# Probabilities transposed by DMA from SBUF to SBUF instead of by TensorE and ScalarE

### What is the reference?

```python
x = x + 0.5 * ffn(layernorm(x))        # FFN with 8 experts, one chosen per row
x = x + attn(layernorm(x))             # the part that is changed
x = x + 0.5 * ffn(layernorm(x))

def attn(x):                           # D 1024, 16 heads of 64
    q, k, v = rope(x @ Wq), rope(x @ Wk), x @ Wv
    scores = q @ k.T / 8 + band        # keys at distance of at most 128
    return (softmax(scores) @ v) @ Wout + bout
def ffn(h):
    e = argmax(h @ gate_w.T)           # per row
    return h + expert_w[e] @ h
```

### What does the change do?

The six transposes of a pair, and ScalarE's copy, become one DMA with `transpose=True`, issued by SyncE, from `pp` to `pT`. `pp` gets 3 buffers and `pT` 4 (2 each before), and the rows for the layer norm 3 (4 before), to make room in SBUF. The multiplication with the values moves from pair j-1 to pair j-2 in slot j; its output alternates between two PSUM banks (one of them was `p_t`). The output projection, with what follows it, comes one slot later. The row loads and stores that SyncE issued, and ten early loads of expert weights (11 before), are issued by ScalarE in its own order of work.

```diff
 def wout_slot(n):
-    return MAIN0 + 8 * (n + 1) + 2
+    return MAIN0 + 8 * (n + 1) + 3
...
-LN_AT = [-4, -3, -2, -1, 2, 4, 6, 8] + ...
+LN_AT = [-4, -3, -2, 0, 2, 4, 6, 8] + ...
...
-        p_t = ps.enter_context(nc.psum_tensor("p_t", [128, 1024], BF16))
-        p_o = ps.enter_context(nc.psum_tensor("p_o", [128, 512], F32))
+        p_o = [ps.enter_context(nc.psum_tensor(f"p_o{i}", [128, 512], F32)) for i in range(2)]
...
+    def turned(j):
+        return s_pt[j % 4], 16 * (j // 4 + 1)
...
-        def turn_p(j):
-            t.wait_ge(s_ex, 2 * j + 2)
-            if j:
-                t.wait_ge(s_ptev, j)
-            for i in range(6):
-                mm = t.transpose(p_t[:, i * 128:(i + 1) * 128],
-                                 pp[j % 2][:, i * 128:(i + 1) * 128], idb[:])
-            mm.then_inc(s_tr, 1)
...
         def weigh(j):
-            t.wait_ge(s_ptev, j + 1)
+            t.wait_ge(*turned(j))
             og = 3 * n + hp // 3
-            if hp % 3 == 0 and og:
-                t.wait_ge(s_on, og)
+            if hp % 3 == 0 and og >= 2:
+                t.wait_ge(s_on, og - 1)
...
-            if 0 <= j < NP:
-                turn_p(j)
-            if 0 <= j - 1 < NP:
-                weigh(j - 1)
+            if 0 <= j - 2 < NP:
+                weigh(j - 2)
...
         def exps(j):
-            if j >= 2:
-                s.wait_ge(s_tr, j - 1)
+            if j >= 3:
+                s.wait_ge(*turned(j - 3))
...
-        def lift_p(j):
-            s.wait_ge(s_tr, j + 1)
-            if j >= 2:
-                s.wait_ge(s_pv, j - 1)
-            s.copy(pT[j % 2][:], p_t[:, 0:768]).then_inc(s_ptev, 1)
...
+            if u in load_at:
+                load_n(load_at[u])
+            if u in loadx1_at:
+                load_x1(loadx1_at[u])
+            if u in store2_at:
+                store_x2(store2_at[u])
...
+            if 0 <= u - (MAIN0 + 111) < EARLY:
+                load_w1(s, u - (MAIN0 + 111))
...
+        for j in range(NP):
+            p.wait_ge(s_ex, 2 * j + 2)
+            if j >= 4:
+                p.wait_ge(s_pv, j - 3)
+            p.dma_start(pT[j % 4][:].rearrange("p (i q) -> p i q", q=128), pp[j % 3][:],
+                        transpose=True).then_inc(s_pt[j % 4], 16)
```

More of the change, by code:

```diff
@@ L109, in span_of @@
     return (CHUNKS if key[0] == "k" else QRANGE)[key[1]]
-LN_AT = [-4, -3, -2, -1, 2, 4, 6, 8] + [MAIN0 + s for s in (8, 13, 18, 23, 30, 37, 45, 53, 66, 76)]
+LN_AT = [-4, -3, -2, 0, 2, 4, 6, 8] + [MAIN0 + s for s in (8, 13, 18, 23, 30, 37, 45, 53, 66, 76)]
 LN_SLOT = {u: t for t, u in enumerate(LN_AT)}
@@ L184, in build_program @@
     s_rp = ring("ld_rope", 2)
-    s_lx = ring("ld_x1n", 4)
+    s_lx = ring("ld_x1n", 3)
     s_x1b = ring("ld_x1", 2)
@@ L230, in build_program @@
     s_ex = sem("exps")
-    s_tr = sem("p_transposed")
-    s_ptev = sem("p_evicted")
+    s_pt = ring("p_transposed", 4)
     s_pv = sem("pv")
@@ L277, in build_program @@
     xnT = [at(f"xnT{i}", 49152 + i * 8192, [128, KC * 512], BF16) for i in range(2)]
[L278 to L282, removed]
+    lx = [at(f"lx{i}", 65536 + i * 4096, [128, D], F32) for i in range(3)]
+    rc = [at(f"rc{i}", 77824 + i * 1024, [128, 512], BF16) for i in range(2)]
+    rsn = [at(f"rsn{i}", 79872 + i * 1024, [128, 512], BF16) for i in range(2)]
+    raw = [at(f"raw{i}", 81920 + i * 1024, [128, 512], BF16) for i in range(4)]
+    t1 = [at(f"t1_{i}", 86016 + i * 1024, [128, 512], BF16) for i in range(3)]
     kk = at("kk", 93184, [128, KC * 1536], BF16)
@@ L287, in build_program @@
     lb = [at(f"lb{i}", 171328 + i * 2048, [128, D], BF16) for i in range(2)]
-    pp = [at(f"pp{i}", 175424 + i * 1536, [128, 768], BF16) for i in range(2)]
-    pT = [at(f"pT{i}", 178496 + i * 1536, [128, 768], BF16) for i in range(2)]
+    pp = [at(f"pp{i}", o, [128, 768], BF16) for i, o in enumerate((175424, 176960, 89088))]
+    pT = [at(f"pT{i}", o, [128, 768], BF16) for i, o in enumerate((178496, 180032, 90624))]
     oo = at("oo", 181568, [128, D], BF16)
@@ L325, in build_program @@
     eof = keep("eof", 25, I32, 4)
+    pT.append(keep("pT3", 768, BF16, 2))
     mxn = keep("mxn", 4, F32, 4)
@@ L353, in build_program, with load_w1 @@
     nb_all = 5
+    EARLY = 10
+    def turned(j):
+        return s_pt[j % 4], 16 * (j // 4 + 1)
+    def load_w1(eng, i):
+        h, k = i // KC, i % KC
+        eng.dma_start(w_k[h][k][:], wbf_d[h, k]).then_inc(s_w1, 16)
     def dense_ready(key):
@@ L516, in weigh @@
                 for i in range(3):
-                    mm = t.matmul(p_o[:, ((hp % 3) * 2 + h) * 65:((hp % 3) * 2 + h + 1) * 65],
-                                  pT[j % 2][:, (h * 3 + i) * 128:(h * 3 + i + 1) * 128],
+                    mm = t.matmul(p_o[og % 2][:, ((hp % 3) * 2 + h) * 65:((hp % 3) * 2 + h + 1) * 65],
+                                  pT[j % 4][:, (h * 3 + i) * 128:(h * 3 + i + 1) * 128],
                                   vv4[:, (qt - 1 + i) % 10, 2 * hp + h, :],
@@ L820, in norm_o @@
                 v.wait_ge(s_tb, TB_ORD[("ot", n - 1)] + 1)
-            o3 = p_o[:, 0:m * 65].rearrange("p (h c) -> p h c", c=65)
+            o3 = p_o[(3 * n + hp // 3) % 2][:, 0:m * 65].rearrange("p (h c) -> p h c", c=65)
             v.wait_ge(s_on, 3 * n + hp // 3)
@@ L888, in vector_program @@
                 x = stat1_at[u]
-                v.wait_ge(s_lx[x % 4], 16 * (x // 4 + 1))
+                v.wait_ge(s_lx[x % 3], 16 * (x // 3 + 1))
                 settled()
@@ L892, in vector_program @@
                     v.wait_ge(s_mv, x)
-                stats(lx[x % 4], mv[:, 2 * x:2 * x + 2]).then_inc(s_mv, 1)
+                stats(lx[x % 3], mv[:, 2 * x:2 * x + 2]).then_inc(s_mv, 1)
             if u in shift1_at:
@@ L899, in vector_program @@
                 rotate(key)
-            if 0 <= j - 1 < NP:
-                norm_o(j - 1)
+            if 0 <= j - 2 < NP:
+                norm_o(j - 2)
         v.wait_ge(s_axev, len(AX_ORD))
@@ L971, in exps @@
                 s.wait_ge(s_mx, 2 * j + h + 1)
-                s.activation(pp[j % 2][:, h * 384:(h + 1) * 384],
+                s.activation(pp[j % 3][:, h * 384:(h + 1) * 384],
                              p_s[:, h * 512: h * 512 + 384], AF.Exp,
                              bias=mxn[:, i:i + 1], scale=-1.0).then_inc(s_ex, 1)
-        def lift_p(j):
-            s.wait_ge(s_tr, j + 1)
-            if j >= 2:
-                s.wait_ge(s_pv, j - 1)
-            s.copy(pT[j % 2][:], p_t[:, 0:768]).then_inc(s_ptev, 1)
         def lift_raw(key):
@@ L1020, in norm1, with load_n, load_x1, store_x2 @@
                 s.wait_ge(s_tb, TB_ORD[("ln", x - 2)] + 1)
-            s.activation(lb[x % 2][:], lx[x % 4][:], AF.Identity, bias=nbt[:, x:x + 1],
+            s.activation(lb[x % 2][:], lx[x % 3][:], AF.Identity, bias=nbt[:, x:x + 1],
                          scale=rst[:, x:x + 1]).then_inc(s_nm, 1)
+        def load_n(x):
+            if x >= 3:
+                s.wait_ge(s_nm, x - 2)
+            s.dma_start(lx[x % 3][:], x1_d[x * 128:(x + 1) * 128, :]).then_inc(s_lx[x % 3], 16)
+        def load_x1(n):
+            if n >= 2:
+                s.wait_ge(s_x2st[n % 2], 16 * (n // 2))
+                s.wait_ge(s_ax, AX_ORD[("gt", n - 2, 1)] + 1)
+            s.dma_start(x2[n % 2][:], x1_d[(n + 1) * 128:(n + 2) * 128, :]
+                        ).then_inc(s_x1b[n % 2], 16)
+        def store_x2(n):
+            for h in range(2):
+                s.wait_ge(*dense_ready(("wo", n, h)))
+            s.dma_start(x2_d[n * 128:(n + 1) * 128, :], x2[n % 2][:]).then_inc(s_x2st[n % 2], 16)
+        load_at = {max(LN_AT[x] - 6, LN_AT[x - 3] - 1 if x >= 3 else -14): x for x in range(18)}
+        loadx1_at = {wout_slot(n) - 4: n for n in range(16)}
+        store2_at = {wout_slot(n) + 2: n for n in range(16)}
         rstd1_at = {LN_AT[x] - 4: x for x in range(18)}
@@ L1042, in scalar_program @@
                 norm1(norm1_at[u])
-            if 0 <= j < NP:
-                lift_p(j)
+            if u in load_at:
[4 more added lines that the diff above has]
+                store_x2(store2_at[u])
+            if u == MAIN0 + 111:
+                s.wait_ge(s_wcv, 16 * 2 * KC)
+                s.wait_ge(s_ro, len(R_ORD))
+                s.wait_ge(s_dn, max(D_ORD[k] for k in D_ORD if k[0] != "wo") + 1)
+                s.wait_ge(s_nm, 18)
+            if 0 <= u - (MAIN0 + 111) < EARLY:
+                load_w1(s, u - (MAIN0 + 111))
         s.drain().then_inc(s_bar, 1)
@@ L1205, in sync_program @@
         p.wait_ge(s_bar, nb_all)
[L1208 to L1247, removed]
+        for j in range(NP):
[4 more added lines that the diff above has]
+                        transpose=True).then_inc(s_pt[j % 4], 16)
         p.drain().then_inc(s_bar, 1)
         p.wait_ge(s_bar, 2 * nb_all)
-        for i in range(early, 2 * KC):
-            load_w1(i)
+        for i in range(EARLY, 2 * KC):
+            load_w1(p, i)
     pad = keep("pad", 8, F32, 4)
```

### Where does the old version spend its time?

How to read it: one execution, slowest core, us unless ns; L and a number is a source line. 1 busy time by engine, 2 the same in 40 slices (tenths; PEclk the granted TensorE clock), 3 DMA queues, 4 the chain that set the end, 5 groups by cost and what they waited for, 6 DMA issues and landing times.

```text
span 966.3 us, 18280 instructions; the slowest of 8 cores (956.2 to 966.3 us)
## 1 busy us (share of the span) xinstructions
PE 709.7 (73%) x4968; PEld 400.8 (41%) x5048; DVE 527.0 (55%) x1377; ACT 477.0 (49%) x782; POOL 324.0 (34%) x317
## 2 busy tenths in 40 slices
PE   5830057999235787889898888889888788419996
PEld 2110023554022344455555555555566555215553
DVE  0032126777142475667667666665667544357783
ACT  0000035465053255667677756676575656126662
POOL 1043023876400343222323312222122101356874
PEclk9965568999668999999999998999999866659999
DMA  8999993653699722649677692211011493274641
GB/s 268 247 180 170 192 195 114 222 189 128 142 221 208 122 45 44 132 92 139 132 132 110 132 156 52 67 44 45 7 45 46 145 329 137 97 275 139 205 164 61
DMA packets 33677, 134.60 MB, mean 139 GB/s; under 512 B 7216, under 2 KB 8880, under 8 KB 28336
## 3 DMA queue, kind: packets, MB, share of 16 engines
q0 software_dynamic: 22784, 79.62, 41.5%
q1 hardware_dynamic: 10800, 53.82, 16.8%
HBM read 157.95 MB, written 50.33 MB: 216 GB/s over the span
## 4 chain that ended last, share of the span: by engine, by line
PE 52%; DMA 16%; DVE 13%; issue 10%; ACT 4%; POOL 2%; another core or an unknown queue 1%; DVEq 1%; SPq 0%; ACTq 0%; POOLq 0%
PE big L397 13%; PE p_d L558 11%; DMA xs<-x,idx 7%; PE p_d L543 6%; PE p_d L534 4%; DMA xtg<-xt 4%; DVE raw L859 3%; PE p_a L598 3%; DMA lx<-x 3%; PE p_t L500 2%; PE big L461 2%; DMA x<-x 2%; PE p_s L488 2%; ACT pp L972 2%; DVE p_s L809 2%
## 5 line engine op out<-in xcount | busy, mean ns | idle before, releaser
L1158 POOL TENSOR_TENSOR t<-raw,rc 128x512 bf16<-128x512 bf16 (+2 forms) x80 | 81.2, 1017 | 376.9 <-ACT raw L992 361.5
L972 ACT ACTIVATE pp<-p_s,mxn 128x384 bf16<-128x384 f32 x256 | 139.4, 584 | 92.4 <-DVE mxn L809 90.8
L397 PE MATMUL big<-w,xTs 128*128 x745 | 180.3, 393 | 3.6 <-ACT xTs L945 1.1
L809 DVE CUSTOM_DVE_ANT_0 p_s<-p_s,msk 128x384 f32<-128x384 f32 x256 | 137.5, 578 | 39.0 <-PE p_s L488 38.2
L980 ACT COPY pT<-p_t 128x768 bf16<-128x768 bf16 x128 | 102.6, 802 | 54.7 <-PE p_t L500 51.6
L397 PEld LDWEIGHTS big<-w,xTs 128*128 128x128 bf16 x768 | 75.5, 100 | 88.2 <-issue 12.8
L859 DVE TENSOR_TENSOR raw<-p_a,rsn 128x512 bf16<-128x512 f32 (+2 forms) x80 | 48.6, 608 | 81.0 <-PE p_a L569 80.4
L769 DVE SCALAR_TENSOR_TENSOR xs<-big,xs 128x512 f32<-128x512 f32 x96 | 64.8, 689 | 34.3 <-PE big L397 32.8
L920 ACT ACTIVATE lnv<-smv,epsc 128x1 f32<-128x1 f32 x48 | 14.2, 295 | 138.4 <-DVE smv L734 138.3
L413 PE MATMUL ptx<-idb,xn 128*128 128x128 bf16 x384 | 32.1, 232 | 68.2 <-ACT xn L936 68.2
L1078 POOL TENSOR_SCALAR xs<-xs,sat,sbt 128x1024 f32<-128x1024 f32 x48 | 57.4, 1196 | 54.2 <-ACT xn L936 52.3
(11 more groups left out here) (117 smaller groups left out, 1098.8 us busy)
## 6 DMA issues: line engine op xcount, KB each, us to landing
w<-wexp POOLq DMA_DIRECT2D x16, 1024.0 KB, 43.5
wexp_bf<-wexp POOLq DMA_DIRECT2D x16, 1024.0 KB, 12.2
w<-wexp_bf SPq DMA_DIRECT2D x16, 1024.0 KB, 15.4
xtg<-xt SPq DMA_DIRECT2D x5, 2048.0 KB, 18.2
lx<-x SPq DMA_DIRECT2D x18, 512.0 KB, 9.8
x<-x SPq DMA_DIRECT2D x16, 512.0 KB, 5.9
x2d<-x SPq DMA_DIRECT2D x16, 512.0 KB, 3.2
wv<-wqkv POOLq DMA_DIRECT2D x1, 2048.0 KB, 24.9
```

The costliest lines, as they stand in the source:

```text
L397: mm = t.matmul(dst, lhsT, w_k[p][k][:, bass.ds(v, 512)], start=k == 0, stop=k == KC - 1)
L809: v.tensor_tensor_reduce(sc, sc, edge, 1.0, -NEG, ALU.add, ALU.min, mxn[:, i:i + 1]).then_inc(s_mx, 1)
L972: s.activation(pp[j % 2][:, h * 384:(h + 1) * 384], p_s[:, h * 512: h * 512 + 384], AF.Exp, bias=mxn[:, i:i + 1], scale=-1.0).then_inc(s_e ...
L1158: g.tensor_tensor(t1[i % 3][:, 0:m * 128], raw[i % 4][:, 0:m * 128], rc[c % 2][:, f0:f0 + m * 128], ALU.mult).then_inc(s_t1, 1)
```

### How long did it take before?

| | |
|---|---|
| median of 3 runs | 973.52 us (973.41 to 1003.33) |
| the profiled execution, its own time | 967.85 us |
| its span (core 6, the slowest; cores 956.2 to 966.3) | 966.3 us |
| PE busy, over the span | 709.7 us, 73% |
| DVE busy | 527.0 us, 55% |
| ACT busy | 477.0 us, 49% |
| POOL busy | 324.0 us, 34% |
| chain that ended last | PE 52%, DMA 16%, DVE 13%, issue 10%, ACT 4% |

### What did the forecast say?

The prediction took TensorE to limit attention, busy 71.19 of 80 us. From 973.5 us it took off 69.7 for transposes, added 20 for loop and clock and 7 for small terms: 931 us, between 900 and 1005 us.

### What happened to the run time?

The edit cost 12.8% of the run time.

The changed kernel takes 1097.73 us (median of 4 runs, 1090.28 to 1105.88), the kernel before 974.26 us: a ratio of 1.128, 95% interval 1.123 to 1.133. The profiled execution took 1098.91 us, its span 1097.1 us on core 4; the other cores lie between 1053.4 and 1092.3 us, a spread of 44 us, where before it was 10 us. Some executions of any kernel here run several per cent longer, with a lower granted clock on one die; the medians count them, the ratios do not, and where only one undisturbed run of the kernel before was at hand no ratio is given.

A forecast was written before the change was run, and what follows sets the result against it.

The forecast's parts named there:

- The price of a transpose: In attention slots, each transposing DMA was put at 4 to 5 us, hidden within about 8 us at slots of 3 us.
- The other side that was named: Transposes on one queue set the slot: 4.5 us for each of 128, about 1085 us; slower by over 2% had 0.25.
- What was said in passing: Converting weights on the same DMA engines makes the queue of transposes likelier to set the slot in the first half; no size.
- What TensorE gives back: In attention's 128 slots, six transposes fewer each take 69.7 us off TensorE; 20 us of it does not come back.
- the loop of scores, maximum and exponentials: With one scores buffer, slots with little dense work can't shrink below 2.62 us; 20 us together with the clock.
- the clock: Where the loop sets attention's pace, TensorE's busy share falls and part of its granted clock may go; within the 20 us.
- The small terms: Shorter ring of row buffers, row loads queued behind ScalarE's work and later last slots add 7 us together.

### Why was the prediction wrong?

The prediction was 931 us, faster, with a range to 1005 us; the kernel took 1097.7 us, 12.8% slower. The main cause of the measured outcome: a transposing DMA is held behind transfers of 1 MB on the shared DMA engines, and ScalarE's exponentials and TensorE's products with the values wait for it. With the transposes alone put back on TensorE the kernel took 1012.2 us, 85.6 us less; against the kernel before, timed beside each, the loss was 4.6% in place of 12.8%. On core 4 a transpose landed in 2.8 us (median) in the calm pairs (63 to 111, with few large transfers), and in 18.9 us beside the early loads of expert weights (the last 16 pairs). With the conversion of weights (16 pieces of 1 MB beside the first 64 pairs) left out, these pairs went from 309.8 to 252.9 us, where with the transposes alone put back they took 272.1 us; with the early loads moved behind attention the last 16 went from 87.7 to 52.1 us. The times of sets of pairs are means of the 8 cores.

- **The price of a transpose (the step that failed).** It was put at 4 to 5 us, from a row load of 512 KB, and called hidden, since an exponential waits only for the transpose of three pairs before, about 8 us. As a typical value that was even high: 2.8 us. But a typical value doesn't decide where each transfer has a deadline; the longest ones do. In the first 64 pairs of core 4 the maximum was 33.7 us, and ten exponentials waited 59.6 us in all. The profile before held the warning, in its chain of waits (start, length, what):

```profile
783.42 21.71 DMA x<-x
```

  This is a row load, 5.9 us at the median, that met the early weight loads. It delayed rows that the slots hardly waited for: the last 16 pairs took 52.2 us there, and 52.1 us in the changed kernel with no weight loads beside them. The transposes made a DMA something that every slot waits for twice, once in the exponentials and once in the products.

- **The other side that was named.** 1085 us was forecast for a queue on which each transpose takes 4.5 us, slot after slot, against 3.6 us for a slot before. The measured slots of the kernel before were 3.84 us (487.2 us for 127), and with that the same sum gives 973.5 + 128 * 0.66 = 1058 us. That 1085 came near was luck, for the mechanism was another: one transpose takes SyncE 1.21 us to issue, and with the same queue and no conversion 63 slots took 252.9 us, 4.0 us each, as before the change. What was said in passing, that the conversion makes it likelier in the first half, was the larger part; the early weight loads near the end, 35.5 us, were not named at all. They are ten pieces of 1 MB close together, issued by ScalarE.

- **What TensorE gives back.** 69.7 us were taken off and 20 us put back for the loop of scores, maximum and exponentials and for the clock. That was too much gained. Where no big transfer disturbs, little came back: in pairs 63 to 111 TensorE worked 138.8 in place of 154.0 us and ScalarE 79.7 in place of 115.9 us, and the stretch took 177.4 in place of 180.5 us. With the conversion left out of both kernels, pairs 0 to 111 took 252.9 + 173.7 in place of 254.4 + 179.6 us, 7.4 us less for some 60 us of TensorE's transposes (0.54 us in each of 111 slots, by the 69.7 us over 128). Part of the 69.7 us was never TensorE's to give: groups of matmuls overlap in this profile, so in the calm pairs the group of transposes counted 25.7 us, and without it TensorE was busy only 15.2 us less. The wait of TensorE's scores for the exponentials rose from 5.3 to 17.3 us in the calm pairs, and ScalarE, without its copy, waited 71.1 us for the maxima in place of 33.2 us. By these waits, a TensorE that is busy 89% of a stretch of attention (71.2 of 80 us) did not mean that TensorE's work alone set the slot, but its work and the handovers between engines that follow each other in a slot. This is read from the waits; no run changed the handovers. The granted clock there was 0.93 against 0.94 before, so the clock took nothing in calm pairs; in the last 16 it was 0.55, against 0.66 before. It did not make them long, for with the weight loads moved away they took 52.1 us at 0.64 (core 0).

- **The small terms.** 7 us were put down for the row buffers, ScalarE's loads and the late slots. With everything changed but the transposing DMA the mean core took 1000.7 in place of 962.1 us, 38.6 us more: 19.3 before the first exponential, where five row loads of 5 to 9.3 us follow each other in the chain of the changed kernel's core 4 and one of 9.6 us stands in that of the kernel before, and 17.6 in the first 64 pairs. The 17.6 us seem to need the conversion: with it left out and all else changed, these pairs took 252.9 us, no more than before, but no run has the rearrangement without both the conversion and the transposing DMA. Three row buffers in the kernel before cost 3.7 us of the start. Whether the rest before the first exponential comes from loads issued late in ScalarE's order, or from the one layer norm that moved a slot later, no run separates.

- **The slowest core.** The waits for transposes differ from core to core (the last 16 pairs took 81.9 to 100.1 us), so the spans spread over 44 us in place of 10, and the metric takes the largest: 131 us on the slowest core for 114 us on the mean of the cores.

"Issuing engines are not separate DMA queues", says the Trainium skill in "DMA: Bandwidth & Descriptors", in the section of that name: what is issued by different engines runs on the same 16 DMA engines. The trace agrees: the transposes were issued by SyncE, the conversion by GpSimd and the early weight loads by ScalarE, and both of these held them.

### What carries over to other kernels?

Before a per-slot step is moved to DMA, look at what else uses DMA in the same slots, and compare the longest landing, not the median, with the slack of the buffers; a small load that already takes several times its median beside large transfers is the warning. Work taken off an engine that is 89% busy is worth little when the slot is a round of handovers: read first which engine's wait would grow. Where large transfers must stay, smaller pieces helped only in part here: with the conversion in pieces of 256 KB, in smaller packets too, 22 of 57 us came back.

### What did the runs show of the hardware?

On core 4 of the changed kernel, a transpose of 128x768 bf16 from SBUF to SBUF takes 1.21 us to issue on SyncE and lands in 2.7 us at best and 2.8 us at the median in the calm pairs; its data move as 768 packets of 256 B. In one collision with the conversion 32 packets of 32 KB ran, 16 at a time and of about 3 us each, and for 6 us no packet of a transpose started; over 320 us, 40 of 46080 did so while 16 such packets were in flight. Beside these transfers the issuing engine stands too: SyncE took up to 23.4 us to issue one transpose (median of all 1.21 us), and ScalarE stood 6.30 us in the issue of a single store of rows at 656.88 us, in the middle of its order of work:

```profile
656.88 6.30 ACTq L1030 DMA_DIRECT2D x2d<-x  x1
```
